# Step 0's SUM plane multiplied once, chunk 0's statistics on ScalarE, and the late piece's statistics behind the last even rows

**Trace summary.** The page is one execution under the profiler, slowest core; times in us unless marked ns, Lnnn a source line. Parts: engine busy times, 40 slices in busy tenths (PEclk is TensorE's granted clock), DMA queues, the critical chain, the costliest instruction groups (busy, mean ns, idle before and its releaser), DMA issues.

```text
span 1540.8 us, 38179 instructions
## 1 busy us (share of the span) xinstructions
PE 1490.6 (97%) x14592; PEld 1247.9 (81%) x14592; DVE 1236.4 (80%) x2277; ACT 816.9 (53%) x1062; POOL 1134.4 (74%) x589
## 2 busy tenths in 40 slices
PE   2799999999999999999999999999999999999997
PEld 1688889888889888889888889888889887888886
DVE  7787887887888888887887888888888887878852
ACT  1455555555555555555555555555555554555554
POOL 3477787777787777787777887777887776877777
PEclk9899999999999999999999999999999999999999
DMA  9377877778877777877788877778877788777734
GB/s 311 125 280 286 309 271 258 268 278 293 305 266 267 265 281 293 302 266 265 267 283 294 295 257 275 269 288 294 290 263 268 269 293 294 276 251 262 277 141 178
DMA packets 140614, 415.07 MB, mean 269 GB/s; under 512 B 8592, under 2 KB 8976, under 8 KB 140432
## 3 DMA queue, kind: packets, MB, share of 16 engines
q1 hardware_dynamic: 70800, 207.05, 40.1%
q10 hardware_dynamic: 69632, 205.54, 34.8%
HBM read 207.03 MB, written 205.52 MB: 268 GB/s over the span
## 4 chain that ended last, share of the span: by engine, by line
PE 91%; POOL 2%; DVE 2%; DMA 2%; issue 1%; SPq 1%; ACT 1%; POOLq 0%; ACTq 0%; DVEq 0%
PE odd L298 26%; PE squeeze L264 21%; PE even L298 19%; PE shared L298 13%; PE shared L319 6%; PE even L319 2%; PE odd L319 1%; PE squeeze L282 1%; POOL stage L567 1%; DMA image<-expand_w_dram 1%; DVE pieces L618 1%; POOL image L559 1%; DMA image<-x_dram 1%; PE squeeze L272 1%; PE squeeze L276 1%
## 5 line engine op out<-in xcount | busy, mean ns | idle before, releaser
L567 POOL TENSOR_TENSOR stage<-stage,image 128x784 f32<-128x784 f32 x256 | 515.6, 2014 | 287.9 <-ACT stage L461 287.9
L618 DVE BATCH_NORM_STATS2 pieces<-image 128x6 f32<-128x392 f32 x1024 | 497.0, 552 | 26.6 <-DMA image<-x_dram 26.0
L559 POOL TENSOR_TENSOR image<-e_kept,image 128x784 f32<-128x784 f32 x256 | 501.6, 1974 | 7.2 <-ACT e_kept L453 7.2
L461 ACT ACTIVATE stage<-stage,e_bias 128x784 f32<-128x784 f32 x256 | 243.2, 951 | 218.2 <-DVE stage L713 142.0
L264 PE MATMUL squeeze<-image,wsq 128*64 128x392 f32 x2048 | 345.3, 495 | 1.2 <-ACT rows L426 1.2
L264 PEld LDWEIGHTS squeeze<-image,wsq 128*64 128x64 f32 x2048 | 144.8, 138 | 180.8 <-issue 178.9
L298 PE MATMUL odd<-p_high,w_high 64*128 64x398 f32 x1536 | 269.9, 346 | 0.0
L298 PE MATMUL odd<-p_low,w_high 64*128 64x398 f32 x1536 | 266.3, 341 | 0.0
L298 PE MATMUL odd<-p_high,w_low 64*128 64x398 f32 x1536 | 265.9, 341 | 0.0
L453 ACT ACTIVATE e_kept<-shared,e_bias 128x784 f32<-128x784 f32 x160 | 146.6, 916 | 193.6 <-PE shared L319 166.5
L683 DVE TENSOR_TENSOR p_low<-planes,p_high 128x784 fp32r<-128x784 f32 x128 | 155.1, 1212 | 59.7 <-ACT p_high L433 58.3
(11 more groups left out here) (76 smaller groups left out, 2118.5 us busy)
## 6 DMA issues: line engine op xcount, KB each, us to landing
image<-x_dram SPq DMA_DIRECT2D x256, 784.0 KB, 7.5
out_dram<-image ACTq DMA_DIRECT2D x128, 784.0 KB, 5.7
out_dram<-stage ACTq DMA_DIRECT2D x128, 784.0 KB, 4.8
image<-expand_w_dram SPq DMA_DIRECT2D x2, 576.0 KB, 11.6
wsq_raw<-squeeze_w_dram SPq DMA_DIRECT2D x1, 128.0 KB, 12.8
image<-expand_w_dram SPq DMA_DIRECT2D x2, 64.0 KB, 12.1
averager<-group_mean_dram SPq DMA_DIRECT2D x1, 64.0 KB, 9.8
sq_bias_raw<-squeeze_b_dram SPq DMA_DIRECT2D x2, 0.2 KB, 9.5
```

Of the source, the lines that this page charges most:

```text
L461: act.activation(rows_of, rows_of, ACT.Relu, bias=e_bias[:, chunk:chunk + 1]).then_inc(e3_relu, 1)
L559: pool.tensor_tensor(res, e1_kept[j % 2][:, :, :], res, ALU.add).then_inc(e1_out, 1)
L567: pool.tensor_tensor(rows_of, rows_of, x_rows, ALU.add).then_inc(e3_out, 1)
L618: dve.bn_stats(pieces[:, k, 2 * q + h, :], images[b][:, k, h, q * QC:(q + 1) * QC]).then_inc(pieces_done, 1)
```

**Timings so far.**

- time, median of 3 (lowest to highest): 1543.3 us (1541.98 to 1543.44)
- the profiled execution, its span: 1542.65 us, 1540.8 us
- granted TensorE clock, mean: 0.994
- TensorE matmul (PE) busy: 1490.6 us (97%)
- VectorE (DVE) busy: 1236.4 us (80%)
- GpSimd (POOL) busy: 1134.4 us (74%)
- ScalarE (ACT) busy: 816.9 us (53%)
- 3x3 matmuls, 1x1 matmuls, squeeze matmuls (PE lines): L298, L319, L264
- batch statistics (DVE L618): 1024 instructions, 497.0 us

**Task.**

```python
xn = _gn(x)                                   # (x - mean) / sqrt(var + 1e-5), per image and group of 16 channels
s  = relu(einsum('oc,nchw->nohw', squeeze_w, xn) + squeeze_b)     # 64 channels
e1 = relu(einsum('oc,nchw->nohw', expand1x1_w, s) + expand1x1_b)  # 256 channels
e3 = relu(conv3x3(s, expand3x3_w, padding=1) + expand3x3_b)       # 256 channels
return x + concatenate([e1, e3], axis=1)
```

**Change tried.** Step 0 takes the form of steps 1 and 2, with one SUM plane and a base from VectorE. The sums and sums of squares of chunk 0 (less its first pixel) are taken by ScalarE in four passes per image, whose elementwise output goes to the planes tile and is not used; VectorE turns them into a mean and a variance. VectorE's statistics of the piece that lands last are put behind step 1's odd rows. The orders on ScalarE, GpSimd and SyncE are changed along with it. The diff, cut to its core; lines that begin with # say whose part it is:

```diff
-    FOUR = (1, 2)
+    FOUR = (0, 1, 2)
...
-    E1_IN_EVEN, E1_IN_ODD = (2, 4), (0,)
+    E1_IN_EVEN = (0, 2, 4)
...
 # SyncE, the loads of image i + 2
                             if g == 0:
                                 sp.wait_ge(e1_stored[b][g][c], (i - b) * 8 + 16)
+                                load(i + 2, b, g, c)
                             sp.wait_ge(e3_out, 2 * (i * SUBS + g * MC + c + 1))
                             load(i + 2, b, g, MC + c)
-                            if g == 0:
-                                load(i + 2, b, g, c)
...
 # TensorE, period
+                tile1(i, 0)
                 diff_plane(i, 0)
-                tile1(i, 0)
-                upper_rows(i, 0)
-                lower_rows_sum(i, 0)
+                sum_plane(i, 0)
+                upper_plane(i, 0)
                 tile1(i, 1)
-                lower_rows(i, 0)
+                lower_plane(i, 0)
...
 # ScalarE
+            def statistic(i, b, g, n):
+
+                act.wait_ge(landed[b][g][0], (i - b) * 8 + 16)
+                if (g, n) == (0, 0):
+                    wait(act, channels_done, i * CHANNEL_STEPS)
+                wait(act, act_sums_done, ACT_SUMS * i + 2 * g + n)
+
+                nowhere = planes[:, :, :, :].rearrange("p (h n) r c -> p h (n r c)", h=HALVES)
+                act.activation(nowhere, x_block(b, g, 0), (ACT.Identity, ACT.Square)[n], bias=images[b][:, 0, 0, 0:1],
+                               scale=-1.0, accum_out=act_sums[:, g, n:n + 1]).then_inc(act_sums_done, 1)
...
 # ScalarE, period
+                relu1(i, 0)
                 if k > 0:
                     relu3(m, k - 1, 3, 1)
                 keep_diff(m, k, 0)
-                relu1(i, 0)
                 round_planes(i, 1, 0)
                 round_planes(i, 1, 1)
+                round_rows(i, 1)
                 if k > 0:
                     store3(m, k - 1, 3)
+                relu1(i, 1)
                 relu3(m, k, 0, 0)
-                relu1(i, 1)
-                round_rows(i, 1)
...
                 store1(i, b, 0, 0)
+                if has_next:
+
+                    act.wait_ge(p_low_done, i * SUBS + SUBS)
+                    statistic(i + 1, 1 - b, 1, 0)
+                    statistic(i + 1, 1 - b, 1, 1)
                 relu1(i, 3)
+                relu3(m, k, 1, 0)
                 store3(m, k, 0)
-                relu3(m, k, 1, 0)
...
                 relu3(m, k, 2, 0)
-
-                if has_next:
-                    unload_squeeze(i + 1, 0)
                 relu3(m, k, 2, 1)
                 store1(i, b, 1, 0)
+
+                if has_next:
+                    unload_squeeze(i + 1, 0)
+                if has_second:
+                    statistic(i + 2, b, 0, 0)
+                store1(i, b, 1, 1)
                 if has_next:
                     unload_squeeze(i + 1, 1)
-                store1(i, b, 1, 1)
+                if has_second:
+                    statistic(i + 2, b, 0, 1)
                 store3(m, k, 2)
                 if has_next:
                     unload_squeeze(i + 1, 2)
                     round_rows(i + 1, 0)
                     unload_squeeze(i + 1, 3)
+                keep_diff(m, k, 3)
+                if has_next:
                     round_planes(i + 1, 0, 0)
-                keep_diff(m, k, 3)
-                if has_next:
                     round_planes(i + 1, 0, 1)
...
 # GpSimd, period
+                add1(i, b, 0)
                 if k > 0:
                     finish3(m, k - 1, 3, 1)
-                add1(i, b, 0)
+                s_split_low(i, 1)
+                add1(i, b, 1)
                 finish3(m, k, 0, 0)
-                add1(i, b, 1)
                 finish3(m, k, 0, 1)
-                s_split_low(i, 1)
...
 # VectorE
+            def channel_sums(i, b):
+
+                count = HALVES * HROWS * W
+                wait(dve, mean_done, i)
+                dve.wait_ge(act_sums_done, ACT_SUMS * (i + 1))
+                dve.tensor_reduce(act_sum, act_sums[:, :, :].rearrange("p g n -> p n g"), AXIS.X,
+                                  ALU.add).then_inc(act_sum_step, 1)
+                dve.wait_ge(act_sum_step, 2 * i + 1)
+                dve.tensor_scalar(act_part, act_sum[:, 0:1], 1.0 / count, act_sum[:, 0:1], ALU.mult,
+                                  ALU.mult).then_inc(act_sum_step, 1)
+                dve.tensor_scalar(mean_var[:, 0, 0:1], act_sum[:, 0:1], -1.0 / count, images[b][:, 0, 0, 0:1], ALU.mult,
+                                  ALU.add).then_inc(channels_done, 1)
+                dve.wait_ge(act_sum_step, 2 * i + 2)
+                dve.tensor_scalar(mean_var[:, 0, 1:2], act_sum[:, 1:2], act_part, 1.0 / count, ALU.subtract,
+                                  ALU.mult).then_inc(channels_done, 1)
...
+            def planes_free(i, later):
+
+                dve.wait_ge(act_sums_done, ACT_SUMS * (i + 1) + 2 * later)
...
 # VectorE, period
                 combine(i, 1, 0)
                 combine(i, 1, 1)
-                if first:
-                    for g, c in ((0, 2), (0, 0), (0, 3), (0, 1), (1, 2)):
-                        statistics(1, 1, g, c)
+                base(m, k, 0)
+                add_even(m, k, 0)
                 low(i, 1, 0)
-                add_even(m, k, 0)
+                add_odd(m, k, 0)
                 low(i, 1, 1)
-                if has_next:
-                    statistics(i + 1, 1 - b, 1, 0)
-
-                add_odd(m, k, 0)
+                if k == 0:
+                    statistics(1, 1, 1, 2)
+
                 if has_next:
                     statistics(i + 1, 1 - b, 1, 1)
                 base(m, k, 1)
+                if has_next:
+                    pieces_wait(i + 1, 2 * HALVES)
                 add_even(m, k, 1)
                 if has_next:
+                    channel_statistics((1, 2))
+                add_odd(m, k, 1)
+                if has_next:
                     statistics(i + 1, 1 - b, 1, 3)
-                    pieces_wait(i + 1)
-                add_odd(m, k, 1)
-                if has_next:
-                    channel_statistics(i + 1, range(KC))
+                    pieces_wait(i + 1, 0)
+                    channel_sums(i + 1, 1 - b)
+                    channel_statistics((3,))
                     norm_means(i + 1)
...
                     norm_weights(i + 1)
+                add_even(m, k, 2)
+                if has_next:
                     norm_bias(i + 1)
-                add_even(m, k, 2)
                 add_odd(m, k, 2)
+
                 if has_second:
-                    for n, (g, c) in enumerate(((0, 2), (0, 0), (0, 3), (0, 1))):
-                        statistics(i + 2, b, g, c, n == 0)
-                if has_next:
+                    for n, c in enumerate((2, 1, 3)):
+                        statistics(i + 2, b, 0, c, n == 0)
+                if has_next:
+                    planes_free(i + 1, has_second)
                     combine(i + 1, 0, 0)
```

More of the change, by code:

```diff
@@ L20 @@
 NORM_STEPS = 13
+ACT_SUMS = 4
 PLANES = 4
@@ L42, in fire_kernel @@
     E1S = QUARTERS * MC
+    CHANNEL_STEPS = KC + 1
     assert 2 * S == P and C == 2 * E and MC == 2 and KS == 3
@@ L98, in fire_kernel @@
         pieces = sb("pieces", [P, KC, HALVES * QUARTERS, STATS_WIDTH])
+        act_sums = sb("act_sums", [P, BANDS, 2])
         mean_var = sb("mean_var", [P, KC, 2])
@@ L112, in e1_banks @@
         def e1_banks(j):
-            return even_banks if j in E1_IN_EVEN else odd_banks if j in E1_IN_ODD else shared_banks
+            return even_banks if j in E1_IN_EVEN else shared_banks
         mean_ps = sq_banks[1][:, QC:QC + 2 * KC].rearrange("p (k t) -> p k t", t=2)
@@ L117, in fire_kernel @@
         shift_ps = sq_banks[1][:, QC + 3 * KC:QC + 3 * KC + 1]
+        act_sum = sq_banks[1][:, QC + 3 * KC + 1:QC + 3 * KC + 3]
+        act_part = sq_banks[1][:, QC + 3 * KC + 3:QC + 3 * KC + 4]
         norm_ps = sq_banks[1][:, QC + 3 * KC + 4:QC + 9 * KC + 4].rearrange("p (n k) -> p n k", k=KC)
@@ L153, in fire_kernel @@
         channels_done = sem("channels_done")
+        act_sums_done = sem("act_sums_done")
+        act_sum_step = sem("act_sum_step")
         mean_done = sem("mean_done")
@@ L269, in group_means @@
             def group_means(i):
-                pe.wait_ge(channels_done, i * KC + KC)
+                pe.wait_ge(channels_done, i * CHANNEL_STEPS + CHANNEL_STEPS)
                 wait(pe, rows_done, i * QUARTERS)
@@ L308, in tile1 @@
                 if banks is even_banks:
-                    pe.wait_ge(even_added, i * SUBS + SUB_OF_E1[j])
-                elif banks is odd_banks:
-                    wait(pe, odd_added, i * SUBS + SUB_OF_E1[j])
+                    wait(pe, even_added, i * SUBS + SUB_OF_E1[j])
                 else:
@@ L337, in lower_rows_sum @@
                 wait(pe, odd_added, i * SUBS + s)
-                pe.wait_ge(e1_relu, i * E1S + 1)
                 plane(odd_banks, s // MC, SUM, s % MC, True, False)
@@ L520, in period @@
```

(61 more changed lines are left out.)

**Effect.** Slower: a run takes 4.2% more time than it did.

| | before | after |
|---|---|---|
| median, lowest to highest | 1542.6 us (1540.28 to 1543.44) | 1606.8 us (1599.27 to 1617.6) |
| ratio, 95% interval | | 1.0424 (1.0363 to 1.0485) |
| profiled execution, its span | 1542.65 us, 1540.8 us | 1606.13 us, 1604.3 us |
| granted TensorE clock, mean | 0.994 | 0.979 |

What follows compares the result with a forecast made beforehand. TensorE, busy 97% of the span, was taken to bound the kernel. From 1543 us, 52 saved on the SUM plane and 13 added for waits gave about 1504 us, range 1490 to 1526.

Steps and rivals of the forecast that it cites:

- small waits for VectorE: At the group means or a late base, TensorE waits 0.2 to 0.6 us per image, 6 to 19 us in all.
- The step that failed: Before the group means, VectorE has 0.4 us more work in 1.63 us less time, so about level with TensorE.
- The saved plane: In step 0, TensorE multiplies SUM once instead of twice: about 1.63 us less per image, 52 us for 32 images.
- The late piece has time to land: Statistics of the late-landing piece, moved later on VectorE, have time to land; no cost counted.
- ScalarE's passes cost nothing: Step 1's two ScalarE passes, estimated 1.8 us each, stand where it idled 2.56 us; nothing counted.
- The rival named in the prediction: VectorE, GpSimd, ScalarE in turn late by 1.6 us or more per image: 1545 us; within 0.2% 0.03, slower 0.05.

Runs made afterwards that it cites:

- the run with both edits: Changed kernel with band 1's combines and low parts taking one operand from PSUM, band 0's chunks 1 to 3 statistics from a weight tile without landing wait: 1503.4 us.

**Why the prediction was wrong.**

The prediction was 1504 us: 52 us saved on TensorE, less some 13 us of small waits for VectorE. The kernel took 1606.8 us.

**The main cause: VectorE's operations with two operands in SBUF stood still while GpSimd worked, and the new base of step 0 stands right behind them.** Five such operations begin a period: the combines that make band 1's planes (SUM, DIFF, UPPER with LOWER) and the two low parts of these planes. With one operand of the five taken from PSUM (a zero, so the planes are not the picture's), and nothing else changed, the changed kernel took 1525.1 us, 82 us less, and TensorE's waits for this base went from 64.0 to 1.6 us. The same edit on the kernel before was worth 1.6 us by the medians (1542.8 to 1541.2). There the combine was free, and mainly the low parts were blocked, off the path; the change made the combine wait for GpSimd as well and hung the base behind it. In a mid-run period the combine of UPPER and LOWER took 2.68 us, where the operation beside it with one PSUM operand, of the same size, took 0.96. The Trainium skill has the rule: in "SBUF — State Buffer", section "Who interferes with whom", a VectorE instruction with two SBUF inputs contends with a GpSimd instruction that reads SBUF, and the later one blocks until the first has ended. The trace agrees: GpSimd's addition began 0.23 us before the combine, which ended 0.83 us after GpSimd did.

**The step that failed: pricing VectorE by durations read in the old order.** The prediction counted VectorE's work in the stretch before the group means (0.4 us more in 1.63 us less time) and found it level with TensorE, 0.2 to 0.6 us of wait per image. That does not follow from its own figures: 1.0 us of slack less 0.4 and 1.63 leaves VectorE 1.0 us late, 33 us in all, and the sum would have been some 1524 us. With the blocking taken away the group means were late by 0.41 us (12.2 us in 30 waits), so the size came out, but not by this count: that is luck. The counted operations were right: a base is 1.9 us, and the chain that ends the sums takes about 0.6 us. But the combine and the low parts were assumed to keep their old durations, and with the new order they did not. Before, the combine began at 752.29 us and GpSimd's first operation of the period at 752.35: VectorE was 0.06 us ahead, and it was ahead in all 32 periods.

```profile
752.29 0.96 DVE L676 TENSOR_TENSOR planes<-rows 128x784 f32<-128x784 f32 x1
...
752.35 2.66 POOL L567 TENSOR_TENSOR stage<-stage,image 128x784 f32<-128x784 f32 x1 [0.88 <-ACT stage L461]
```

The change puts the first 1x1 tile at the head of the period, ScalarE's relu of it at the head of ScalarE's, and GpSimd's addition of it at the head of GpSimd's; GpSimd now begins first in 29 of 32 periods. The combine of UPPER and LOWER went from 0.96 to 2.50 us on average at the start of a period, and the low parts there from 1.45 to 1.77. With GpSimd's first two operations exchanged back, that combine fell to 1.02 us and the kernel to 1569.2 us, but the low parts stayed blocked. In the changed kernel the waits for this base and the group means came to (64.0 + 17.7) / 31, or 2.6 us per image, where 0.2 to 0.6 were predicted.

**The saved plane: right.** With the PSUM operand, and band 0's statistics taken without a wait for the landing, TensorE was busy 1435.5 us for 1490.6 before, 55 us less for the 52 predicted, and the kernel took 1503.4 us. In the changed kernel it was busy 1469.5 us with the same matmuls, 34 us that the prediction had no term for: the mean granted clock was 0.979, and 0.994 in the other two. In a mid-run period that took 49.4 us TensorE stood 2.45 us before a plane, until 836.99. In the stretches from 837.0 us on, the granted clock (the third number from the right) reads:

```profile
837.00:839.00 2.00, 2.00 (x18) 2.00 (x20) 2.00 (x2) 1.56 (x2) 2.00 (x2) 0.84 1.00 296
839.00:842.50 3.50, 3.50 (x28) 3.50 (x28) 3.50 (x4) 1.75 (x2) 3.50 (x2) 0.60 0.58 227
842.50:846.00 3.50, 3.50 (x42) 3.50 (x40) 3.24 (x6) 3.29 (x4) 3.50 (x3) 1.00 0.57 227
```

In 3.5 us TensorE began 28 matmuls and, at the full clock, 42. The 0.60 mixes the two levels, 1.2 and 2.4 GHz: pairs of matmuls that began between 838.37 and 841.33 took 0.53 to 0.54 us, and those from 841.90 on 0.34 to 0.35.

**"The late piece has time to land": true of that piece, and the others were overlooked.** The prediction looked at band 1's last piece. VectorE's wait for image pieces rose from 26 to 160 us, on band 0's chunks, in part because VectorE, with 120 us less of statistics, comes sooner. The chain runs from a relu of the 1x1 expansion through a store and the load behind it to the statistics, shown here in an early period:

```profile
312.87 0.57 ACT e_kept L467
...
314.61 9.05 DMA out_dram<-image
...
324.63 10.44 DMA image<-x_dram
...
335.57 1.49 DVE pieces L646 x3
```

With those statistics taken from a weight tile, without a wait for the landing, the changed kernel took 1568.6 us, 38 us less. Beside the PSUM operand the same edit was worth 22 us (1525.1 to 1503.4). What makes the landings late, the order of the loads or of the stores among ScalarE's passes, was not separated.

**"ScalarE's passes cost nothing": about right for the passes.** A pass took 1.61 us and 0.18 us more to read the sum, for an estimate of 1.8, and VectorE's waits show none for ScalarE's sums. But with the statistics moved and the SUM plane put back twice, the kernel still took 1560.5 us, 18 us more than before. In its profiled execution (1553.7 us) the waits for the group means were 13.6 us, 0.44 each, in the size that the prediction gave for them. They run through VectorE: the late piece's statistics and the chain of the sums now stand between step 1's odd rows and the group means. In a period of the run with both edits, VectorE took the odd rows at 834.27 us and TensorE began the group means at 838.35, after standing 0.43. Whether the passes also delay stores and so landings was not separated.

**The rival named in the prediction** (VectorE late by 1.6 us or more, 1545 us at the worst) named the late base and the late landing that came, at too low a price.

**What to carry to other kernels.**

Read a VectorE duration together with what GpSimd did at that moment: an operation with two SBUF operands that is quick today may be quick by a few hundredths of a microsecond of order. A blocked operation is shown as busy, so look for a group whose longest and shortest durations differ (0.96 and 2.68 us here) before new work is hung behind it. Where such an operation is on the path, let one operand come from PSUM (measured here with a zero alone, and not with an operand that has to be brought there), or let GpSimd begin after it (38 us here); and where a piece is saved on the bounding engine, follow the engine that must answer sooner through its whole period.

**What the hardware showed that was not expected.**

- The blocking goes both ways: GpSimd's addition behind a blocked combine took 2.62 us for 1.88.
- In a bad period two operations of the combine were hit, not one, in VectorE's timeline of the changed kernel:

```profile
830.34 2.26 DVE L721 TENSOR_TENSOR planes<-rows 128x392 f32<-128x392 f32 x1
832.52 2.65 DVE L724 TENSOR_TENSOR planes<-rows 128x784 f32<-128x784 f32 x1
```

The first has 392 elements and took 0.56 us in the period before. It took 2.25 to 2.26 us in 11 of the 32 periods, all of them over 49 us, and in 3 where band 0's statistics did not wait for the landing. So a late start is not only carried on but can grow, which fits late landing and blocking adding to each other.
